# adj's transfers issued by GpSimd with int32 turned into bf16 on the way, six landing buffers, in a two-layer graph attention kernel

## The chip, the cores and the metric

The kernel runs on one core of a Trainium2 chip. The metric is the device time of one execution in microseconds, smaller is better. The kernel before takes 689.53 us, the median of two runs (687.53 and 691.53).

## The reference

x is 4096 x 64, adj is 4096 x 4096 in int32 with values 0 and 1 (64 MB, the only large input). Two attention layers follow each other, each over the same mask adj, and each inside a residual and a layer norm over the 64 features:

```python
# layer 0: rows are x, columns are entity_embs (4096 x 64)
scores = (Wh @ a1)[:, None] + (We @ a2)[None, :]
e = jnp.where(scores > 0, scores, ALPHA * scores)
e = jnp.where(adj > 0, e, NEG_BIG)
attention = jax.nn.softmax(e, axis=1)
h_prime = attention @ entity_embs + item_embs        # then elu
x = _layernorm(x + elu(h_prime), axis=-1)
# layer 1: the same form with wh = x @ weight_w on both sides, slope 0.01
e = (wh @ a_src)[:, None] + (wh @ a_dst)[None, :]
scores = jnp.where(edge_index > 0, leaky_relu(e), NEG_INF)
out = jax.nn.softmax(scores, axis=1) @ wh + bias
x = _layernorm(x + out, axis=-1)
```

Only whether an element of adj is positive counts.

## The kernel before

**Mask.** adj is read once, in layer 0, in 64 halves: half H is the left or right 2048 columns of row tile H // 2 (128 rows), 1 MB in int32. A half lands in one of three buffers `adj_in[:, H % AB, :]` and is converted into the fp8 tile `v`, which stays in the on-chip memory for both layers. ScalarE converts the tiles in `ACT_TILES` (0 to 3, 4, 6, 8, 10, 20, 24) with a Tanh (L494, `convert`); VectorE converts the others with a comparison (L676, `compare`). The semaphores `tanh_done` and `compared` count them, and `wait_v` waits for one.

**Chunks.** Each layer goes over its 32 row tiles in five chunks of 4, 8, 8, 8 and 4 tiles; C = 0 to 4 is layer 0. In a chunk there are 32 steps J, one for each block of 128 columns: TensorE turns the mask block onto the scores with the diagonal matrices D (L921), VectorE (L780) or ScalarE (L593) adds the clipped scores from `S_row`, ScalarE takes the exponential (L601), TensorE sums (L882, L889). Between the steps VectorE does the next chunk's preparation: row maxima of v times u (L697, four pieces a tile), the diagonals at J = 30, and the conversions. `halves_at(C, J)` says which halves of chunk C + 1 are converted in step J; the first ten halves (`AHEAD`) are converted by ScalarE before chunk 0.

**Setup.** Before chunk 0, X (the rows of x, issued by ScalarE) and VE (entity_embs, issued by SP) land, each 1 MB. GpSimd multiplies X by the first vector (L451), VectorE multiplies VE by the second (L637), and VectorE sums both over the features (L638, L640). Then come the extremes over all rows (L645 to L648), an all-reduce over the partitions on GpSimd (L447), scalars, and u, spread to all partitions by VectorE, TensorE and ScalarE. The row of S goes out to memory and comes back by three transfers that GpSimd issues (L455, L458). The name L464 stands for a small subtraction on the weights of layer 1, L466 for two copies behind it.

**Epilogue.** The end of chunk C (normalising, ELU, layer norm, the scores for layer 1) runs during chunk C + 1. For all but the last chunk of a layer it is on GpSimd (L374 to L411, 17 steps), with reciprocals and reductions by VectorE at J = 7, 13, 17 and 21 in between: `rden`, `tot1` (L730), `tot2` (L734), then the two score sums.

**Queues.** SP issues the loads of W0, the vectors, VE, then all 64 halves of adj (L296): half H waits until half H - 3 is converted. Between them it stores the u and S rows of the chunk before and loads the next chunk's S row. GpSimd's queue holds no adj transfer.

Of the kernel before, what the change touches and what calls it, by code (L numbers as in the profile page):

```python
# [1 line left out]

# [12 lines left out]
P = 128  # L15
# [11 lines left out]
def build(nc, x, adj, E, W0, a0, W1, a1, bias, out):  # L27
# [17 lines left out]
    ACT_TILES = {rt for tiles in BY_ACT for rt in range(JT)[tiles]}  # L45
    AHEAD = 2 * (WIDTHS[0][0] + 1)
    EARLY_J = 10
    SEED_AHEAD = 2
# [4 lines left out]
    ZB = 3  # L53
    AB = 3
    BANK = 512
# [6 lines left out]
    with ExitStack() as ctx:  # L62
        def sb(name, shape, dt=F32):
            return ctx.enter_context(nc.sbuf_tensor(name, shape, dt))
# [5 lines left out]
        v_bytes = v[:, :, :].bitcast(I8)  # L70
        adj_in = sb("adj_in", [P, AB, HALF], I32)
        u_row = sb("u_row", [P, N], BF16)
# [219 lines left out]
        def _(sp):  # L292
            def load_half(H):
                if H >= AB:
                    wait_v(sp, H - AB)
                sp.dma_start(adj_in[:, H % AB, :], adj[H // 2 * P:(H // 2 + 1) * P, H % 2 * HALF:(H % 2 + 1) * HALF])\  # L296
                    .then_inc(adj_landed[H % AB], 16)

            def load_S(C):
# [26 lines left out]
            sp.dma_start(VE[:, :, :], E.rearrange("(n p) f -> p n f", p=P)).then_inc(e_loaded, 16)  # L326
            for H in range(AHEAD):
                load_half(H)
            for C in range(NCH):
                for J in range(JT):  # L330
                    for H in halves_at(C, J):
                        load_half(H)
                if C == NC - 1:
                    sp.wait_ge(max_done, pieces_before(NC))
                    sp.wait_ge(scr_written, written(NC - 2))
                    for c in range(NC - 2):
                        load_u(c)
                    load_S(NC)
                    store_rows(NC - 2)
                    sp.wait_ge(scr_written, written(NC - 1))  # L340
                    load_u(NC - 2)
                    store_rows(NC - 1)
                    sp.wait_ge(scr_written, written(NC))
                    load_S(NC + 1)
                elif 1 <= C < NC:
                    store_rows(C - 1)
                    load_S(C + 1)
                elif NC < C < NCH - 1:
                    load_S(C + 1)
                if C > NC:  # L350
                    store_out(C - 1)
# [3 lines left out]

        def epilogue(eng, ns, link, C, sums=None, squares=None, inverse=None, scores=None):

# [20 lines left out]
            if C in LASTS:  # L378
                reciprocal(C)
            eng.wait_ge(rden_done, C + 1)  # L380
            link(ns.tensor_tensor(h, h, per_row(rden[:, 0:n]), ALU.mult))  # L381
# [3 lines left out]
            if layer(C) == 0:  # L385

                ns.tensor_scalar(tAf, tBf, 0.0, -3.0e38, ALU.min, ALU.max).then_inc(min_done, 1)
                eng.wait_ge(min_done, C + 1)
                link(ns.tensor_tensor(tBf, tBf, tAf, ALU.subtract))
# [8 lines left out]
            if C in LASTS:  # L398
                sums(C)
            eng.wait_ge(tot1_done, C + 1)  # L400
            link(ns.tensor_scalar(mean[:, 0:n], tot1[:, 0:n], -1.0 / F, 0.0, ALU.mult, ALU.add))
            link(ns.tensor_tensor(tBf, tBf, per_row(mean[:, 0:n]), ALU.add))
            ns.tensor_tensor(tAf, tBf, tBf, ALU.mult).then_inc(sq_done, 1)
            (squares if C in LASTS else inverse)(C)
            eng.wait_ge(rstd_done, C + 1)
# [9 lines left out]
        def reciprocal(C):  # L415
            nc.vector.wait_ge(flag_added, C + 1)
            nc.vector.reciprocal(rden[:, 0:R(C)], o[:, 0:R(C), F]).then_inc(rden_done, 1)  # L417
# [3 lines left out]
        def _(pool):  # L421
            link = chain(pool, pool_chain, [0])
            g = nc.gpsimd
            g.memset(identf[:, :], 0.0).then_inc(ident_done, 1)
            g.memset(W1p[:, :], 0.0).then_inc(memsets, 1)
# [5 lines left out]
            for tiles in BY_ACT:  # L431
# [5 lines left out]
            g.affine_select(out=identf[:, :], in_=identf[:, :], compare_op=ALU.not_equal, fill=1.0,  # L437
                            base=0, pattern=[[-1, P]], channel_multiplier=1).then_inc(ident_done, 1)

            def inverse(C):  # L440
# [4 lines left out]
            def extremes(l):  # L445
# [6 lines left out]
                .then_inc(xprod_done, 1)  # L452
            extremes(0)
            pool.wait_ge(rows_saved, 1)
            pool.dma_start(s_scr[0, :].rearrange("(n m) -> n m", m=P), rowsS[:, :]).then_inc(S_first_written, 16)  # L455
# [9 lines left out]
            for half in range(2):  # L465
                g.tensor_copy(W1p[:, half * F1 + F:(half + 1) * F1], identf[:, (half + 1) * F - 1:(half + 1) * F])\  # L466
                    .then_inc(W1p_done, 1)
            for C in range(NCH):
                if C in LASTS:
                    inverse(C)  # L470
                else:
                    epilogue(pool, g, link, C, inverse=inverse)
                if C == NC - 1:
                    extremes(1)
# [480 lines left out]
```

## Time and profile before

| | before |
|---|---|
| median of 2 runs | 689.53 us |
| the profiled execution's own time | 688.35 us |
| its span, first to last instruction | 686.1 us |
| granted TensorE clock, mean | 0.941 |
| busy: VectorE (DVE) | 588.5 us, 86% |
| busy: TensorE (PE) | 522.6 us, 76% |
| busy: ScalarE (ACT) | 518.3 us, 76% |
| busy: GpSimd (POOL) | 169.4 us, 25% |
| moved by the transfers | 76.48 MB, of which SP's queue (q1) 73.58 |

The rows of the section below are from the page of this execution and from views of its trace. A row of a timeline has the start in us, the duration in us, the engine, the line, the operation, what it writes and reads, and in brackets how long the engine stood idle before it and what ended that. q1 is SP's queue of transfers, q10 ScalarE's, q0 GpSimd's. A busy share says how full an engine was, not whether the end depends on it.

### The profile page before, as it was taken

What the parts mean: (1) busy time and instruction counts of PE and PEld (TensorE: products, weight loads), DVE (VectorE), ACT (ScalarE), POOL (GpSimd) and SP (SyncE); (2) the same over time, 40 slices, a digit from 0 to 9 for tenths busy, and PEclk for the clock granted to TensorE, in tenths of its full rate; (3) what the DMA queues carried; (4) which work ended last, traced back from release to release, by engine and by line L of the source; (5) the groups of instructions that cost most, each with busy time, mean ns of one, the idle gap of its engine ahead of it and who ended that gap; (6) DMA issues with size and microseconds to landing.
All of it is one profiled execution on the core that took longest, in us unless ns stands there. A gap on an engine that the chain in (4) does not pass through costs nothing.

```text
span 686.1 us, 14471 instructions
## 1 busy us (share of the span) xinstructions
PE 522.6 (76%) x6005; PEld 229.8 (33%) x6005; DVE 588.5 (86%) x965; ACT 518.3 (76%) x593; POOL 169.4 (25%) x146
## 2 busy tenths in 40 slices
PE   1204787996989869898998704878897978899894
PEld 1002344443434324443454402323333323333341
DVE  1999999999778997888645979999999999798685
ACT  0665997997979978786865604997997989688773
POOL 3030000453006540174048000001310440142150
PEclk9999989998989999999998955999999999999998
DMA  8888785776574744440200000000000000000000
GB/s 185 312 296 340 269 303 204 253 244 237 206 245 134 293 159 185 135 147 29 70 2 2 17 31 1 1 32 2 1 9 32 1 16 1 17 1 17 1 17 9
DMA packets 18633, 76.48 MB, mean 111 GB/s; under 512 B 6552, under 2 KB 8776, under 8 KB 10376
## 3 DMA queue, kind: packets, MB, share of 16 engines
q1 hardware_dynamic: 16520, 73.58, 30.4%
q10 hardware_dynamic: 1792, 1.18, 0.9%
q0 software_dynamic: 256, 0.80, 0.5%
q8 instruction: 47, 0.77, 0.4%
q14 instruction: 18, 0.15, 0.1%
HBM read 74.47 MB, written 1.09 MB: 110 GB/s over the span
## 4 chain that ended last, share of the span: by engine, by line
DVE 28%; PE 14%; issue 4%; ACT 4%; POOL 3%; POOLq 0%; DVEq 0%; ACTq 0%
DVE junk L697 15%; PE acc L882 8%; DVE zps L780 7%; PE zps L921 4%; ACT Pm L601 3%; PE acc L889 1%; DVE D L719 1%; DVE tAB L672 1%; POOL tAB L411 0%; DVE tot L730 0%; DVE tot L734 0%; PE zps L856 0%; POOL rstd L443 0%; POOL tAB L410 0%; POOL tAB L390 0%
## 5 line engine op out<-in xcount | busy, mean ns | idle before, releaser
L601 ACT ACTIVATE Pm<-zps,ebias 128x1024 f32<-128x1024 f32 (+1 forms) x320 | 293.6, 935 | 109.5 <-DVE zps L780 80.6
L697 DVE CUSTOM_DVE_ANT_0 junk<-v,u_row 128x1024 int8<-128x1024 int8 (+2 forms) x256 | 320.9, 1294 | 0.1
L921 PE MATMUL zps<-D,v 128*128 128x128 bf16 x2048 | 175.7, 226 | 50.8 <-DVE D L719 34.7
L780 DVE SCALAR_TENSOR_TENSOR zps<-S_row,tau_col,zps 128x1024 f32<-128x1024 f32 (+1 forms) x136 | 142.1, 1051 | 60.9 <-PE zps L921 58.5
L921 PEld LDWEIGHTS zps<-D,v 128*128 128x128 fp8e4 x2048 | 120.5, 100 | 211.3 <-issue 87.6
L593 ACT ACTIVATE zps<-S_row,ntau_col 128x1024 f32<-128x1024 f32 (+1 forms) x184 | 176.6, 960 | 5.3
L882 PE MATMUL acc<-Pm,VE 128*32 128x512 f32 (+1 forms) x1280 | 153.0, 552 | 16.3 <-ACT tAB L536 8.4
L882 PE MATMUL acc<-Pm,X 128*32 128x512 f32 (+1 forms) x1280 | 145.4, 527 | 23.9 <-ACT Pm L601 17.5
L374 POOL TENSOR_TENSOR tAB<-flag,totW 128x520 f32<-128x520 f32 (+1 forms) x8 | 9.3, 1166 | 331.5 <-issue 196.8
L889 PE MATMUL acc<-Pm,ones 128*32 128x256 f32 (+1 forms) x1280 | 88.7, 351 | 0.0
L889 PEld LDWEIGHTS acc<-Pm,ones 128*32 128x32 f32 x1280 | 43.8, 117 | 75.7 <-issue 66.6
L676 DVE TENSOR_SCALAR v<-adj_in 128x2048 fp8e4<-128x2048 int32 x44 | 61.8, 1405 | 0.0
L494 ACT ACTIVATE v<-adj_in,tanh_bias 128x2048 fp8e4<-128x2048 int32 x20 | 39.5, 1993 | 6.5 <-DMA adj_in<-in_adj 6.5
L882 PEld LDWEIGHTS acc<-Pm,X 128*32 128x32 f32 x1280 | 25.4, 109 | 46.6 <-ACT Pm L601 31.0
L882 PEld LDWEIGHTS acc<-Pm,VE 128*32 128x32 f32 x1280 | 26.1, 111 | 36.5 <-ACT Pm L601 13.4
L442 POOL TENSOR_SCALAR var<-tot 128x8 f32<-128x8 f32 (+1 forms) x10 | 7.4, 738 | 66.0 <-DVE tot L734 66.0
L697 DVE DVE_READ_ACCUMULATOR2_ANT um<- 128x1 f32 x256 | 21.2, 83 | 0.0
L834 PE MATMUL zps<-D,onesb 128*128 128x512 bf16 x9 | 5.3, 605 | 15.6 <-DVE D L725 15.6
L381 POOL TENSOR_TENSOR o<-o,rden 128x512 f32<-128x512 f32 (+1 forms) x8 | 11.0, 1377 | 22.5 <-DVE rden L417 22.5
L443 POOL TENSOR_TENSOR rstd<-var,mhalf 128x8 f32<-128x8 f32 (+1 forms) x10 | 15.8, 1578 | 0.8
L510 ACT ACTIVATE u_row<-zps 128x512 bf16<-128x512 f32 x9 | 5.3, 597 | 12.1 <-PE zps L834 12.1
L377 POOL TENSOR_TENSOR o<-o,tAB 128x520 f32<-128x520 f32 (+1 forms) x8 | 10.4, 1294 | 13.1 <-ACT o L548 6.7
(138 smaller groups left out, 258.7 us busy)
## 6 DMA issues: line engine op xcount, KB each, us to landing
adj_in<-in_adj SPq DMA_DIRECT2D x64, 1024.0 KB, 5.0
S_row<-S_rows_scratch SPq DMA_DIRECT2D x5, 512.0 KB, 3.6
S_row<-S_rows_scratch SPq DMA_DIRECT2D x3, 256.0 KB, 3.3
u_row<-u_row_scratch SPq DMA_DIRECT2D x3, 256.0 KB, 3.5
out<-tAB SPq DMA_DIRECT2D x3, 256.0 KB, 2.6
S_row<-S_rows_scratch POOLq DMA_DIRECT2D x1, 512.0 KB, 10.6
S_row<-S_rows_scratch POOLq DMA_DIRECT2D x1, 256.0 KB, 5.6
out<-tAB SPq DMA_DIRECT2D x2, 128.0 KB, 2.0
```

The costliest lines, as they stand in the source:

```text
L377: ns.tensor_tensor(o[:, 0:n, :], o[:, 0:n, :], tA[:, 0:n, :], ALU.add).then_inc(flag_added, 1)
L381: link(ns.tensor_tensor(h, h, per_row(rden[:, 0:n]), ALU.mult))
L443: g.tensor_tensor(rstd[:, 0:R(C)], var[:, 0:R(C)], mhalf[:, 0:R(C)], ALU.pow).then_inc(rstd_done, 1)
L494: a.activation(v[:, H // 2, H % 2 * HALF:(H % 2 + 1) * HALF], adj_in[:, H % AB, :], ACT.Tanh, bias=tanh_bias[:, :], scale=40.0, saturate=F ...
L593: a.activation(zps[:, buf("step", n), 0:R(C) * P], S_row[:, C % 2, 0:R(C) * P], ACT.Relu, bias=ntau_col[:, n % JT:n % JT + 1]).then_inc(se ...
L601: a.activation(Pm[:, k % PB, 0:R(C) * P], zps[:, buf("step", k), 0:R(C) * P], ACT.Exp, bias=ebias[:, int(seeded(k)), J:J + 1])\
L676: d.tensor_scalar(v[:, H // 2, H % 2 * HALF:(H % 2 + 1) * HALF], adj_in[:, H % AB, :], 0.0, 0.5, ALU.is_gt, ALU.subtract, saturate=False). ...
L697: d.tensor_tensor_reduce(out=junk[:, at % 2, 0:cols.stop - cols.start], in0=v_bytes[:, rt, cols], in1=u_row[:, cols], scale=1.0, scalar=-3 ...
L780: d.scalar_tensor_tensor(z, S_row[:, C % 2, 0:R(C) * P], tau_col[:, J:J + 1], z, ALU.max, ALU.add).then_inc(z_done, 1)
L882: last = t.matmul(acc[s * F + f:s * F + f + G, 0, 0:w], V[:, f:f + G], Pm[:, k % PB, s * w:(s + 1) * w], start=first, stop=end)
L889: last = t.matmul(acc[q * G:(q + 1) * G, 1, 0:w], ones[:, :], Pm[:, k % PB, q * w:(q + 1) * w], start=first, stop=end)
L921: last = t.matmul(zps[:, buf("step", k), r * P:(r + 1) * P], v[:, chunks[C][1] + r, J * P:(J + 1) * P], D[:, C % 2, r, :], start=(r * P % ...
```

## The change

SP no longer loads adj. GpSimd issues the 64 halves, and the landing buffers are bf16, so that each transfer turns int32 into bf16 on the way; there are six buffers of half the bytes each, and half H waits until half H - 6 is converted. The conversions of ScalarE and VectorE are the same instructions at the same places in their programs, with a bf16 input.

The places of the loads on GpSimd are written out: six right after the constants, three after the first all-reduce, those up to the end of chunk 1's tiles behind the setup's last copies, and for chunks 2 to 4 a number given by `PRE` ahead of the epilogue, four inside it (`between`), and the rest behind it.

```diff
--- before.py
+++ after.py
@@ -1,4 +1,5 @@
 from contextlib import ExitStack
+from itertools import islice
 
 import concourse.bass as bass
 from concourse import mybir
@@ -44,6 +45,7 @@
     BY_ACT = (slice(0, 4), slice(4, 12, 2), slice(20, 28, 4))
     ACT_TILES = {rt for tiles in BY_ACT for rt in range(JT)[tiles]}
     AHEAD = 2 * (WIDTHS[0][0] + 1)
+    PRE = (0, 10, 10, 4)
     EARLY_J = 10
     SEED_AHEAD = 2
     LAG = 2
@@ -51,7 +53,7 @@
     GT = 4
     PB = 3
     ZB = 3
-    AB = 3
+    AB = 6
     BANK = 512
     FIRSTS = (0, NC)
     LASTS = (NC - 1, NCH - 1)
@@ -68,7 +70,8 @@
 
         v = sb("v", [P, JT, N], FP8)
         v_bytes = v[:, :, :].bitcast(I8)
-        adj_in = sb("adj_in", [P, AB, HALF], I32)
+
+        adj_in = sb("adj_in", [P, AB, HALF], BF16)
         u_row = sb("u_row", [P, N], BF16)
         S_row = sb("S_row", [P, 2, CW])
         Pm = sb("Pm", [P, PB, CW])
@@ -290,12 +293,6 @@
 
         @block.sync
         def _(sp):
-            def load_half(H):
-                if H >= AB:
-                    wait_v(sp, H - AB)
-                sp.dma_start(adj_in[:, H % AB, :], adj[H // 2 * P:(H // 2 + 1) * P, H % 2 * HALF:(H % 2 + 1) * HALF])\
-                    .then_inc(adj_landed[H % AB], 16)
-
             def load_S(C):
                 if C >= 2:
                     sp.wait_ge(z_done, JT * (C - 1) - seeds(JT * (C - 1)))
@@ -324,12 +321,7 @@
             for k in range(2):
                 sp.dma_start(acol[:, k:k + 1], a0[k * F:(k + 1) * F, :]).then_inc(w_loaded, 16)
             sp.dma_start(VE[:, :, :], E.rearrange("(n p) f -> p n f", p=P)).then_inc(e_loaded, 16)
-            for H in range(AHEAD):
-                load_half(H)
             for C in range(NCH):
-                for J in range(JT):
-                    for H in halves_at(C, J):
-                        load_half(H)
                 if C == NC - 1:
                     sp.wait_ge(max_done, pieces_before(NC))
                     sp.wait_ge(scr_written, written(NC - 2))
@@ -353,7 +345,7 @@
             sp.wait_ge(out_written, stored(NCH - 1))
 
 
-        def epilogue(eng, ns, link, C, sums=None, squares=None, inverse=None, scores=None):
+        def epilogue(eng, ns, link, C, sums=None, squares=None, inverse=None, scores=None, between=None):
 
 
             n = R(C)
@@ -377,6 +369,8 @@
             ns.tensor_tensor(o[:, 0:n, :], o[:, 0:n, :], tA[:, 0:n, :], ALU.add).then_inc(flag_added, 1)
             if C in LASTS:
                 reciprocal(C)
+            if between:
+                between()
             eng.wait_ge(rden_done, C + 1)
             link(ns.tensor_tensor(h, h, per_row(rden[:, 0:n]), ALU.mult))
             if C == 0:
@@ -385,6 +379,8 @@
             if layer(C) == 0:
 
                 ns.tensor_scalar(tAf, tBf, 0.0, -3.0e38, ALU.min, ALU.max).then_inc(min_done, 1)
+                if between:
+                    between()
                 eng.wait_ge(min_done, C + 1)
                 link(ns.tensor_tensor(tBf, tBf, tAf, ALU.subtract))
                 link(ns.tensor_tensor(tBf, tBf, xs, ALU.add))
@@ -397,10 +393,14 @@
                 ns.tensor_tensor(tBf, tBf, per_feature(bias_bc[:, :]), ALU.add).then_inc(y_done, 1)
             if C in LASTS:
                 sums(C)
+            if between:
+                between()
             eng.wait_ge(tot1_done, C + 1)
             link(ns.tensor_scalar(mean[:, 0:n], tot1[:, 0:n], -1.0 / F, 0.0, ALU.mult, ALU.add))
             link(ns.tensor_tensor(tBf, tBf, per_row(mean[:, 0:n]), ALU.add))
             ns.tensor_tensor(tAf, tBf, tBf, ALU.mult).then_inc(sq_done, 1)
+            if between:
+                between()
             (squares if C in LASTS else inverse)(C)
             eng.wait_ge(rstd_done, C + 1)
             ns.tensor_tensor(xs if layer(C) == 0 else tBf, tBf, per_row(rstd[:, 0:n]), ALU.mult).then_inc(new_done, 1)
@@ -421,6 +421,13 @@
         def _(pool):
             link = chain(pool, pool_chain, [0])
             g = nc.gpsimd
+
+            def load_half(H):
+                if H >= AB:
+                    wait_v(pool, H - AB)
+                pool.dma_start(adj_in[:, H % AB, :], adj[H // 2 * P:(H // 2 + 1) * P, H % 2 * HALF:(H % 2 + 1) * HALF])\
+                    .then_inc(adj_landed[H % AB], 16)
+
             g.memset(identf[:, :], 0.0).then_inc(ident_done, 1)
             g.memset(W1p[:, :], 0.0).then_inc(memsets, 1)
             g.memset(totW[:, F:F1], float(N)).then_inc(memsets, 1)
@@ -436,6 +443,8 @@
             pool.wait_ge(ident_done, 1)
             g.affine_select(out=identf[:, :], in_=identf[:, :], compare_op=ALU.not_equal, fill=1.0,
                             base=0, pattern=[[-1, P]], channel_multiplier=1).then_inc(ident_done, 1)
+            for H in range(AB):
+                load_half(H)
 
             def inverse(C):
                 pool.wait_ge(tot2_done, C + 1)
@@ -451,6 +460,8 @@
             g.tensor_tensor(xprod, X[:, :, 0:F], wbc[:, 0, :].unsqueeze(1).broadcast_to([P, JT, F]), ALU.mult)\
                 .then_inc(xprod_done, 1)
             extremes(0)
+            for H in range(AB, AB + SETUP_AT):
+                load_half(H)
             pool.wait_ge(rows_saved, 1)
             pool.dma_start(s_scr[0, :].rearrange("(n m) -> n m", m=P), rowsS[:, :]).then_inc(S_first_written, 16)
             pool.wait_ge(S_first_written, 16)
@@ -465,9 +476,18 @@
             for half in range(2):
                 g.tensor_copy(W1p[:, half * F1 + F:(half + 1) * F1], identf[:, (half + 1) * F - 1:(half + 1) * F])\
                     .then_inc(W1p_done, 1)
+            for H in range(AB + SETUP_AT, 2 * WIDTHS[0][0] + 2 * WIDTHS[0][1]):
+                load_half(H)
             for C in range(NCH):
                 if C in LASTS:
                     inverse(C)
+                elif C + 2 < NC:
+                    todo = iter(range(2 * chunks[C + 2][1], 2 * (chunks[C + 2][1] + R(C + 2))))
+                    for H in islice(todo, PRE[C + 1]):
+                        load_half(H)
+                    epilogue(pool, g, link, C, inverse=inverse, between=lambda: load_half(next(todo)))
+                    for H in todo:
+                        load_half(H)
                 else:
                     epilogue(pool, g, link, C, inverse=inverse)
                 if C == NC - 1:
```

The setup on GpSimd before. `ISA` at L447 and L464 is a change of the engine's code; `g<-ext` is the all-reduce.

```order
L451 TENSOR_TENSOR S_row<-X,wbc 128x2048 [waits x_loaded,wbc_saved]
L447 ISA
L447 ISA g<-ext 128x3 [waits ext_done]
L455 DMA S_rows_scratch<-rowsS 32x128 [waits rows_saved]
L458 DMA S_row<-S_rows_scratch 128x512 [waits S_first_written]
L458 DMA S_row<-S_rows_scratch 128x1024
L464 ISA
L464 TENSOR_TENSOR W1p<-W1p,W_first 63x64 [waits W1p_loaded,memsets]
```

The same place on GpSimd now (L460 was L451, L456 was L447, L475 was L464).

```order
L428 DMA adj_in<-in_adj 128x2048 x6
L460 TENSOR_TENSOR S_row<-X,wbc 128x2048 [waits x_loaded,wbc_saved]
L456 ISA
L456 ISA g<-ext 128x3 [waits ext_done]
L428 DMA adj_in<-in_adj 128x2048 [waits tanh_done] x3
L466 DMA S_rows_scratch<-rowsS 32x128 [waits rows_saved]
L469 DMA S_row<-S_rows_scratch 128x512 [waits S_first_written]
L469 DMA S_row<-S_rows_scratch 128x1024
L475 ISA
L475 TENSOR_TENSOR W1p<-W1p,W_first 63x64 [waits W1p_loaded,memsets]
L477 COPY W1p<-identf 128x1 [waits pool_chain]
L477 COPY W1p<-identf 128x1
```

Six halves stand ahead of the product over X, three between the all-reduce and the S rows, and 25 more follow the last copy.

GpSimd now, in the epilogue of chunk 0 (during chunk 1), from the multiplication by the reciprocal to the loads behind it.

```order
L375 TENSOR_TENSOR o<-o,rden 128x4x64 [waits rden_done]
L378 TENSOR_TENSOR tAB<-o,X 128x256 [waits x_loaded,pool_chain]
L381 TENSOR_SCALAR tAB<-tAB 128x4x64 [waits pool_chain]
L428 DMA adj_in<-in_adj 128x2048 [waits compared]
L385 TENSOR_TENSOR tAB<-tAB 128x256 [waits min_done]
L386 TENSOR_TENSOR tAB<-tAB,X 128x256 [waits pool_chain]
L388 TENSOR_SCALAR o<-o 128x4x64 [waits elu_done,pool_chain]
L389 TENSOR_TENSOR tAB<-tAB,o 128x256 [waits pool_chain]
L428 DMA adj_in<-in_adj 128x2048 [waits compared]
L399 TENSOR_SCALAR mean<-tot 128x4 [waits tot1_done]
```

The arithmetic steps are those of before in their order; before, no transfer stood between them. The numbers of a line differ from before's by the lines that the change adds (L389 was L393).

## Rows read from the trace of the kernel before

**Rows 1.** The page, part 1: busy us (share of the span) and instructions of each engine.

```profile
PE 522.6 (76%) x6005; PEld 229.8 (33%) x6005; DVE 588.5 (86%) x965; ACT 518.3 (76%) x593; POOL 169.4 (25%) x146
```

**Rows 2.** Busy us by stretch, its columns named in the first line.

```profile
core 0: us, PE busy (x) PEld busy (x) DVE busy (x) ACT busy (x) POOL busy (x), PEclk, DMA share, GB/s
...
56.00:112.00 56.00, 41.19 (x604) 21.97 (x604) 54.18 (x92) 50.04 (x68) 0.00 (x0) 0.91 0.80 287
...
260.00:330.00 70.00, 65.42 (x770) 29.42 (x772) 58.40 (x82) 54.25 (x58) 25.14 (x17) 0.98 0.31 110
```

**Rows 3.** The tile adj_in: duration ns min/median/max; waits; issue to landing.

```profile
L676 DVE TENSOR_SCALAR v<-adj_in x44: 1209/1224/2201, 56.2 to 327.2; 128x2048 fp8e4<-128x2048 int32 x44
...
  DMA adj_in<-in_adj: 6.5, 4
...
DMA to landing us min/median/max: 4.7/5.0/14.5
```

**Rows 4.** Timeline of the setup: start us, us, engine, line, op, [idle before <-releaser].

```profile
13.13 4.15 POOL L451 TENSOR_TENSOR S_row<-X,wbc 128x2048 f32<-128x2048 f32 x1 [10.57 <-DMA X<-in_x]
16.18 3.25 DVE L637 TENSOR_TENSOR Pm<-VE,wbc 128x2048 f32<-128x2048 f32 x1 [7.37 <-DMA VE<-in_L_gnn_entity_embs]
...
21.78 2.29 DVE L640 TENSOR_REDUCE s_col<-S_row 128x32 f32<-128x2048 f32 x1
...
24.77 0.17 DVE L648 TENSOR_SCALAR ext<-ext 128x2 f32<-128x2 f32 x1
...
25.28 0.38 POOL L447 PARTITION_ALL_REDUCE g<-ext  x1 [8.00 <-DVE ext L648]
```

**Rows 5.** Transfers by window: 7:11, 16:22, 42:45 and 13.5:15; queue: packets, MB, share.

```profile
DMA packets 854, 0.87 MB, mean 218 GB/s; under 512 B 1, under 2 KB 854, under 8 KB 854
...
q1 hardware_dynamic: 343, 2.55, 102.1%
...
q1 hardware_dynamic: 113, 0.85, 68.2%
q0 software_dynamic: 103, 0.41, 33.9%
...
q1 hardware_dynamic: 183, 0.26, 80.5%
q10 hardware_dynamic: 451, 0.10, 45.9%
```

**Rows 6.** The page, part 6: issues, KB each, median us from issue to landing.

```profile
S_row<-S_rows_scratch POOLq DMA_DIRECT2D x1, 512.0 KB, 10.6
```

**Rows 7.** Timeline and waits of GpSimd around its two changes of code.

```profile
35.61 1.12 POOL L458 DMA_DIRECT2D S_row<-S_rows_scratch  x2 [1.43 <-DMA S_rows_scratch<-rowsS]
47.05 1.90 POOL L464 TENSOR_TENSOR W1p<-W1p,W_first 63x64 f32<-63x64 f32 x2 [10.32 <-issue]
49.02 2.20 POOL L466 COPY W1p<-identf 128x1 f32<-128x1 f32 x2
...
POOL g L447 <- issue: 6.1, 1, 6.1
...
POOL W1p L464 <- issue: 10.3, 1, 10.3
```

**Rows 8.** Timeline of VectorE: its first conversion.

```profile
56.20 1.22 DVE L676 TENSOR_SCALAR v<-adj_in 128x2048 fp8e4<-128x2048 int32 x1
```

**Rows 9.** Timelines of chunks 2 and 3: GpSimd's last step, VectorE's steps.

```profile
245.41 2.15 POOL L411 TENSOR_TENSOR tAB<-X,wbc 128x512 f32<-128x512 f32 x1
...
253.64 1.22 DVE L676 TENSOR_SCALAR v<-adj_in 128x2048 fp8e4<-128x2048 int32 x1
...
302.47 0.69 DVE L730 TENSOR_REDUCE tot<-tAB 128x8 f32<-128x512 f32 x1 [1.78 <-POOL tAB L393]
```

**Rows 10.** Timeline of VectorE: first diagonals; a conversion beside a step of GpSimd.

```profile
53.95 0.74 DVE L719 TENSOR_SCALAR D<-identb,g 128x128 bf16<-128x128 bf16 x4
...
213.21 2.06 DVE L676 TENSOR_SCALAR v<-adj_in 128x2048 fp8e4<-128x2048 int32 x1
```

## The prediction

> **What bounds the kernel now.** I read the page's busy times first: VectorE 588.5 us of 686.1, TensorE and ScalarE both near 520 [rows 1]. The change touches only layer 0, where adj is read, so the next view is the windows. Chunk 0 (56 to 112 us) has VectorE busy 54.18 of 56 us; chunk 3 (260 to 330) is TensorE's, 65.42 of 70, with VectorE at 58.40 [rows 2]. The tile view of adj_in then tells who waits for the transfers: only ScalarE, 6.5 us in four waits; no VectorE conversion ever waits for one. A transfer lands 5.0 us after its issue, three are in flight, and a conversion on VectorE takes 1224 ns [rows 3]. So the wait that more buffers could shorten costs 6.5 us on an engine that is not the bound. Where adj matters to the end is the setup: until about 56 us every later step hangs on one chain, X and VE landing, the products and sums over them, the extremes, the all-reduce on GpSimd, then u, the first row maxima and the first diagonals. Any delay in it moves the whole run.
>
> **The sum, part by part.** It stands against the profiled execution's 688.35 us (span 686.1), 1.2 us below the median of 689.53.
>
> *Conversions, 44 on VectorE and 20 on ScalarE: 0.* 1224 ns for 2048 elements [rows 3] is about half of what VectorE takes over as many in a sum, 2.29 us [rows 4], so an int32 input already goes at a doubled rate. The output stays fp8. No row shows a bf16 input with an fp8 output; the bounds are 0 and, if the growing part halved, a gain. The fixed part is at most that of a 128-element step, 0.74/4 = 0.19 us [rows 10], so a halved conversion would take 0.19 + 1.03/2 = 0.71 us, and 44 x 0.52 = 22.7 us would go. I take 0, since the doubled rate is there already and the output, which is the narrow side, stays as it is. The Trainium skill ("DVE: opcode table, instruction layouts, handler registers and perf-mode slots", Perf-mode slots) says that four elements a cycle need source and destination both of 2 bytes, and that an fp8 stream keeps a one-source step at two: by that rule the term is 0.
>
> *ScalarE's 6.5 us of waits: 0.* They go, but VectorE's chain of row maxima runs beside them.
>
> *The setup: +5.4.* Before, SP's queue carried VE and behind it, first in first out, adj; X was on ScalarE's queue. Now GpSimd issues six halves right after its constants, before it waits for X. They are on a queue of their own and share the DMA engines with X and VE, where before only X and VE shared. The volumes: a half at the rate seen with adj alone (2.55 MB in 6 us, 425 GB/s [rows 5]) is 1.05/425 = 2.47 us; X and VE together, 2.1 MB at 0.87 MB in 4 us = 218 GB/s [rows 5], are 9.6 us. So 6 x 2.47 + 9.6 = 24.4 us of work from about 4.5 us on: all is moved at 28.9.
> How two queues share is read from two rows. In 42:45 the S rows (4 KB packets, GpSimd's queue) pass 103 packets while adj (8 KB) passes 113: one for one. In 13.5:15 the small weight loads pass 451 small packets against 183 of VE: small packets go in groups [rows 5]. X's and VE's packets are of 1 KB (854 for 0.87 MB [rows 5]), and four of them would take about as long as one of adj's, so I take equal shares of time. X starts about 4.6, shares with adj till VE starts at 7, and gets 1.2 of its 4.8 us; the other 3.6 take 10.8 at a third: 17.8, landed 18.5, where it was 13.13 [rows 4]. VE has 3.6 by then and needs 2.4 more: 20.2, landed 20.8, was 16.18 [rows 4]. The product over VE (L637) took 3.25 us, 1.1 of them beside GpSimd's product over X (L451, till 17.28), so about 2.2 when alone. Now L451 runs 18.5 to 22.65, L637 ends about 24.9, the two sums of 2.29 each [rows 4] at 29.5, against 24.07: +5.4.
> GpSimd has a second path to the same point. In front of the all-reduce it changes its code. That alone took 6.1 us in the second all-reduce; behind the S rows it took 10.3 us, and L464 began at 47.05, 0.2 us after the S rows landed (the second issued about 36.2, 10.6 us to landing [rows 6, 7]). I read this as: the change of code waits until GpSimd's own transfers have landed. The six halves land near 29.8, so the all-reduce can start at 30.1, against 30.3 by the first path: both give +5. Below, the bound is 0 (X and VE pass first); above, one packet each: rival 2.
>
> *Chunk 0's halves: +0.5.* Halves 9 and on are queued on GpSimd behind the S rows, the second change of code and L464, L466. In before's times (all now +5.4): halves 6 to 8 are issued from 25.7 and occupy 7.4 us, till about 34.6; the S rows, alone behind them, land near 42; 37.8 + 6.1 = 43.9 for the code; 1.90 + 2.20 us of steps [rows 7]: half 9 issued at 48, landed 53.6, half 10 at 56.1. VectorE converts half 10 at 56.20 [rows 8]. Just in time: 0 to 2.
>
> *Halves behind an epilogue: +0.5.* The last two halves of chunks 2 and 3 are issued only after GpSimd's last epilogue step. In chunk 2 this is 245.41 + 2.15 = 247.56, and half 54 is converted at 253.64 [rows 9]: 6.1 us for 0.56 of issuing [rows 7] and 5.0 of landing [rows 3]. 0 to 4.
>
> *Issues inside the epilogue: +1.0.* Each of 64 now costs GpSimd 0.56 us. In chunk 3 VectorE waited for GpSimd's L393 1.78 us already [rows 9]; two issues ahead of it add 1.1, less what TensorE's bound absorbs. 0 to 3. In the others GpSimd has waits of its own that take them in.
>
> *SP's queue: 0*; what remains on it waits for the chunk, not for SP.
>
> Sum: 5.4 + 0.5 + 0.5 + 1.0 = 7.4, so 695.8 beside 688.35, and with the 1.2 to the median **697**. 2% here (13.8 us, so 675.7 and 703.3) is about what a measurement can tell from no change.
>
> **Rivals.**
> 1. *The conversion itself speeds up* (ends below before). If VectorE pairs 16-bit inputs whatever the output, 22.7 us go in layer 0, where it is the bound, and 7.4 come: 688.35 - 22.7 + 7.4 = 673. It decides once a conversion is under about 1.06 us (7.4/44 = 0.17 less). Against it: nothing but the input changed. 0.10.
> 2. *One packet each.* X's and VE's 1 KB packets then wait for an adj packet each, and all three end at 28.9, landed 29.4. L451 till 33.6, L637 till 35.8, sums till 40.4: +16.3 instead of 5.4, 707 to 708. For it the 103 to 113; against it the 451 to 183. 0.12.
> 3. *The conversion on the way slows the transfer.* No row shows one. At 3.7 us a half the setup ends at 22.2 + 9.6 + 4.5 + 1.2 = 37.5 instead of 25.28, +12, in all about 705. At 4.94 the setup is +20, and 15 halves need 74 us in a chunk 0 that leaves 54; the chunks after it gain nothing back: some +30 more, 738. It decides from about 3.7 us. 0.19, around 720.
> 4. *Issuing collides with VectorE.* VectorE's conversion took 2.06 us instead of 1.22 beside a GpSimd step [rows 10], so two engines do hold each other up. If each of 44 conversions met one issue: 44 x 0.56 = 24.6, 721. Against it: a load is released by the end of a conversion, so it is issued while VectorE does something else. 0.05. The Trainium skill ("SBUF — State Buffer", Summary: rules for kernel authors) says that GpSimd's descriptor writing is starved while VectorE runs in a two-port mode, and advises the other queues; by it the delay falls on the transfer, at most 1.2 us each, which six buffers cover except for half 54.
> 5. *The setup takes the transfers in.* X and VE pass first, the all-reduce does not wait: 689 to 691. 0.10.
>
> **How the numbers follow.** The forecast has 0.44 (693 to 702). Faster by over 2%: rival 1 with what it lacks at its edge, 0.08. Slower by over 2%: rivals 2, 3, 4, 0.36. The rest is 0.56. The range 684 to 728 leaves out rival 1 (0.10) and the upper third of rival 3 (0.06).
>
> **What would show it.** VE's landing near 21 us and X's near 18.5 (both under 17: rival 5; both near 29: rival 2). The all-reduce near 30, with its idle time ahead ended by "issue" if the change of code waits. Conversions at 1.22 us (0.7: rival 1). Between two landings in a row 2.5 us (3.7 or more: rival 3). VectorE's first diagonals 5 to 7 us later than 53.95 [rows 10], and the distance from there to the end grown by 2 us at most. Wrong would be the forecast if VectorE waits for adj in chunks 0 to 2 for more than 5 us in all.

## The result: 702.5 us where 687.4 was, and the profile after

The changed kernel takes 702.46 us (median of 11 runs, 701.05 to 706.28), the kernel before 687.43 us (10 runs beside them): ratio 1.020, interval [1.016, 1.024]. The forecast was 697 with 684 to 728 around it. The profiled execution took 701.05 us, its span is 699.2 against 686.1, so 13.1 us are to be found.

The page of the changed kernel: the busy times and the two main queues.

```profile
PE 517.2 (74%) x6005; PEld 227.6 (33%) x6005; DVE 587.5 (84%) x965; ACT 517.5 (74%) x593; POOL 205.8 (29%) x210
...
q0 software_dynamic: 9472, 34.36, 26.9%
q1 hardware_dynamic: 7304, 6.46, 3.1%
```

Beside [rows 1] no engine but GpSimd has become busier; its 64 issues of adj take 40.2 us. VectorE, TensorE and ScalarE do no more work than before, so the 13 us are time in which they stand idle. The view of the tile adj_in (in each line: duration in ns, least, median and most, then the first and last start in us) says that they are not in the conversions nor in a wait for adj:

```profile
L428 POOL DMA_DIRECT2D adj_in<-in_adj x64: 527/546/1477, 2.5 to 322.2; - x64
L696 DVE TENSOR_SCALAR v<-adj_in x44: 1211/1225/2201, 72.4 to 341.4; 128x2048 fp8e4<-128x2048 bf16 x44
L514 ACT ACTIVATE v<-adj_in,tanh_bias x20: 1986/1990/2005, 25.0 to 245.0; 128x2048 fp8e4<-128x2048 bf16 x20
...
  ACT v L514: 9.8, 1
  DVE v L696: 1.5, 1
...
DMA to landing us min/median/max: 5.0/6.9/19.3
```

A conversion takes 1225 ns with a bf16 input, 1224 with int32 [rows 3]. VectorE waits for adj once, 1.5 us. But its first conversion, at 56.20 before [rows 8], starts at 72.4. The loss is in the setup. The timeline of GpSimd there:

```profile
2.52 3.53 POOL L428 DMA_DIRECT2D adj_in<-in_adj  x6
28.16 6.08 POOL L460 TENSOR_TENSOR S_row<-X,wbc 128x2048 f32<-128x2048 f32 x1 [22.11 <-DMA X<-in_x]
39.88 0.38 POOL L456 PARTITION_ALL_REDUCE g<-ext  x1 [5.65 <-issue]
40.15 1.82 POOL L428 DMA_DIRECT2D adj_in<-in_adj  x3
47.94 0.55 POOL L466 DMA_DIRECT2D S_rows_scratch<-rowsS  x1 [5.96 <-DVE rowsS L773]
50.81 1.10 POOL L469 DMA_DIRECT2D S_row<-S_rows_scratch  x2 [2.32 <-DMA S_rows_scratch<-rowsS]
60.41 1.99 POOL L475 TENSOR_TENSOR W1p<-W1p,W_first 63x64 f32<-63x64 f32 x2 [8.51 <-issue]
```

and VectorE's, the products and sums of [rows 4] now, and the first diagonals and conversion:

```profile
27.93 2.29 DVE L657 TENSOR_TENSOR Pm<-VE,wbc 128x2048 f32<-128x2048 f32 x1 [18.92 <-DMA VE<-in_L_gnn_entity_embs]
30.25 2.29 DVE L658 TENSOR_REDUCE t_col<-Pm 128x32 f32<-128x2048 f32 x1
34.34 2.29 DVE L660 TENSOR_REDUCE s_col<-S_row 128x32 f32<-128x2048 f32 x1 [1.80 <-POOL S_row L460]
...
68.55 0.74 DVE L739 TENSOR_SCALAR D<-identb,g 128x128 bf16<-128x128 bf16 x4
...
72.37 1.23 DVE L696 TENSOR_SCALAR v<-adj_in 128x2048 fp8e4<-128x2048 bf16 x1 [1.47 <-DMA adj_in<-in_adj]
```

The sum in these rows. X's product starts at 28.16 instead of 13.13: +15.0. It takes 6.08 us instead of 4.15, as VectorE's product over VE, which started 0.2 us ahead of it, now lies beside it: +1.9. (In e1 below only VectorE's sum lies beside it, and it takes 4.15 again.) GpSimd then changes its code while VectorE sums, and the all-reduce comes 5.65 us behind the product, where it was 8.00 us behind it and waited for VectorE's sums [rows 4]: -2.3. 15.0 + 1.9 - 2.3 = 14.6: the all-reduce is at 39.88 instead of 25.28. The first diagonals are 14.6 later than in [rows 10] too, the first conversion on VectorE 16.2. Behind the diagonals nothing more is lost: of the 16.2, 13.1 are left at the end. From the first diagonals to the end the changed kernel even takes 1.5 us less than before (630.65 against 632.15), at a mean granted clock of 0.952 against 0.941 over the execution; that the clock gives this 1.5 is not shown.

Why X and VE land 15 and 12 us later stands in the transfers of 10 to 20 us (queue, kind: packets, MB, share of the 16 DMA engines; q0 carries adj, q1 VE, q10 X):

```profile
q0 software_dynamic: 434, 1.58, 78.3%
q1 hardware_dynamic: 435, 0.45, 15.7%
q10 hardware_dynamic: 436, 0.45, 12.5%
```

Each queue passes as many packets as the others: they take turns one for one. An adj packet writes 4 KB from 8 KB read, and adj's fill 78% of the time; X's and VE's are of 1 KB: these two get 0.45 MB each in 10 us, where both together had 0.87 MB in 4 us [rows 5].

### The profile page after: what moved, and what is told of

Read it like the earlier page. It is cut to its first block, busy times and chain, and to the rows that moved or that the text cites. A ratio compares the mean times of both kernels' runs of the same rounds, so it can differ in the third digit from the quotient of the medians.

```text
span 699.2 us, 14471 instructions
## 1 busy us (share of the span) xinstructions
PE 517.2 (74%) x6005; PEld 227.6 (33%) x6005; DVE 587.5 (84%) x965; ACT 517.5 (74%) x593; POOL 205.8 (29%) x210
## 4 chain that ended last, share of the span: by engine, by line
DVE 27%; PE 14%; ACT 4%; issue 4%; POOL 3%; POOLq 0%; DVEq 0%; ACTq 0%
DVE junk L717 15%; PE acc L902 7%; DVE zps L800 7%; PE zps L941 4%; ACT Pm L621 3%; PE acc L909 1%; DVE D L739 1%; DVE tAB L692 1%; DVE tot L750 1%; POOL tAB L411 0%; DVE tot L754 0%; PE zps L876 0%; POOL rstd L452 0%; POOL tAB L386 0%; POOL tAB L385 0%
## 5 line engine op out<-in xcount | busy, mean ns | idle before, releaser
L902 PE MATMUL acc<-Pm,VE 128*32 128x512 f32 (+1 forms) x1280 | 150.0, 542 | 16.8 <-ACT tAB L556 8.4
L428 POOL DMA_DIRECT2D adj_in<-in_adj x64 | 40.2, 636 | 103.5 <-DVE v L696 63.8
L696 DVE TENSOR_SCALAR v<-adj_in 128x2048 fp8e4<-128x2048 bf16 x44 | 61.9, 1407 | 1.5 <-DMA adj_in<-in_adj 1.5
L514 ACT ACTIVATE v<-adj_in,tanh_bias 128x2048 fp8e4<-128x2048 bf16 x20 | 39.2, 1992 | 9.9 <-DMA adj_in<-in_adj 9.8
L451 POOL TENSOR_SCALAR var<-tot 128x8 f32<-128x8 f32 (+1 forms) x10 | 7.4, 735 | 62.4 <-DVE tot L754 62.4
L657 DVE TENSOR_TENSOR Pm<-VE,wbc 128x2048 f32<-128x2048 f32 x1 | 2.3, 2291 | 18.9 <-DMA VE<-in_L_gnn_entity_embs 18.9
```

Source lines behind the costliest of these rows:

```text
L428: pool.dma_start(adj_in[:, H % AB, :], adj[H // 2 * P:(H // 2 + 1) * P, H % 2 * HALF:(H % 2 + 1) * HALF])\
L451: link(g.tensor_scalar(var[:, 0:R(C)], tot2[:, 0:R(C)], 1.0 / F, LN_EPS, ALU.mult, ALU.add))
L514: a.activation(v[:, H // 2, H % 2 * HALF:(H % 2 + 1) * HALF], adj_in[:, H % AB, :], ACT.Tanh, bias=tanh_bias[:, :], scale=40.0, saturate=F ...
L696: d.tensor_scalar(v[:, H // 2, H % 2 * HALF:(H % 2 + 1) * HALF], adj_in[:, H % AB, :], 0.0, 0.5, ALU.is_gt, ALU.subtract, saturate=False). ...
L902: last = t.matmul(acc[s * F + f:s * F + f + G, 0, 0:w], V[:, f:f + G], Pm[:, k % PB, s * w:(s + 1) * w], start=first, stop=end)
```

## The experiments

The theory (A): the whole loss is that six halves go ahead of X and VE on another queue and take their turns packet by packet, and neither conversion nor GpSimd's queue costs anything by itself. Rivals: the conversion on the way slows what runs beside it; the change of code waits for GpSimd's own transfers; the steady stage pays too. All ratios are to runs of the kernel before on the same chip. "Diagonals" is how much later than in before's trace VectorE's first diagonals start, "end" how much later the span ends.

**The six halves later.** Both start from the changed kernel.

```diff
-            for H in range(AB):            # right after the constants
-                load_half(H)
...
+            pool.wait_ge(e_loaded, 16)     # behind GpSimd's product over X
+            for H in range(AB):
+                load_half(H)
```

> The changed kernel, with GpSimd's first six halves issued behind its product over X and behind VE's landing, ahead of the all-reduce. Theory 1 (transfers of adj pass packet for packet with X's and VE's, and GpSimd's change of code waits until its own transfers have landed): X lands near 13.1 and VE near 16.2 as in the kernel before, the six halves run from about 18.8 at 2.57 us each and land by 34 to 35, the all-reduce starts 0.2 us after that, +10 on before's 25.28, and the kernel takes 696 to 699 us. Theory 2 (only the sharing; the change of code takes its 6.1 us and waits for nothing): the all-reduce starts near 27, and the kernel takes 688 to 691. Theory 3 (the setup's share is a coincidence and the loss lies in issuing from GpSimd and in the conversion on the way): about 702 as the changed kernel.

Measured: 698.41 us, ratio 1.012 [1.004, 1.021]. GpSimd's timeline:

```profile
15.47 4.15 POOL L458 TENSOR_TENSOR S_row<-X,wbc 128x2048 f32<-128x2048 f32 x1 [12.91 <-DMA X<-in_x]
32.46 0.38 POOL L454 PARTITION_ALL_REDUCE g<-ext  x1 [9.36 <-issue]
...
54.74 2.53 POOL L476 TENSOR_TENSOR W1p<-W1p,W_first 63x64 f32<-63x64 f32 x2 [8.37 <-issue]
```

X's product is back at 15.5 (before 13.13; of the 2.3 more see v3). The change of code lasted 9.36 us, but ended at 32.5, while the sixth half landed near 37: it does not wait for GpSimd's own transfers. So the total lies in the 696 to 699 of theory 1, but not by theory 1's wait: the all-reduce came 7.2 us later than before, where it had 10. It is longer than the 5.65 of the changed kernel, though, where no half was in flight. Diagonals +7.2, and VectorE then waits 3.8 us for half 10.

The second: halves 0 to 2 behind VE, 3 to 5 behind the all-reduce, 6 to 8 behind the S rows.

> The changed kernel with all the same work, in another order on GpSimd: halves 0 to 2 behind the product over X and VE's landing, halves 3 to 5 behind the all-reduce, halves 6 to 8 behind the S rows. Theory 1 (sharing by packets and a change of code that waits for GpSimd's transfers): the three halves land near 26.5 to 27.5, the all-reduce starts at about 27.5, +2; half 9 is issued near 50 and lands near 55, so chunk 0 begins up to 1 us later still; 688 to 691 us. Theory 2 (no wait in the change of code): all-reduce at 25.3, 686 to 689. Theory 3 (the loss is not in the setup): about 702.

Measured: 697.28 us, 1.011 [1.003, 1.019], where 688 to 691 were expected, a miss; diagonals +5.6. The first change of code took 9.47 us with only three halves beside it, and the second is now the longer one, with VectorE's wait for half 10 at 4.7 us:

```profile
57.77 0.74 POOL L478 TENSOR_TENSOR W1p<-W1p,W_first 63x64 f32<-63x64 f32 x2 [12.99 <-issue]
```

So moving the halves away from X and VE moves them into the code changes, and the last ones behind them.

**Long rows.** The changed kernel with X and VE loaded as 32 consecutive rows a partition, one run of 8 KB, in place of every 128th row. With it one of X's memsets moves, and X's load waits for the memsets. The volume and the instructions behind are the same, but the values stand in other places, so the output is not the reference's.

```diff
-            act.dma_start(X[:, :, 0:F], x.rearrange("(n p) f -> p n f", p=P))...
+            act.wait_ge(memsets, 12)
+            act.dma_start(X[:, :, :].rearrange("p n f -> p (n f)")[:, 0:JT * F], x.rearrange("(p n) f -> p (n f)", p=P))...
...                                    # VE's load on SP in the same way
```

> The changed kernel with X and VE loaded as 128 long rows of 8 KB each instead of rows of 256 B, so that the values stand in other places and the output is not the reference's; volume, order and every instruction behind are the same. If sharing is one packet for one packet, X and VE now need 8 packets of 8 KB per engine instead of 64 of 1 KB, pass with the first one or two halves and land near 13 to 15 instead of 28; six halves and both land by 4.3 + 15.4 + 5 = 25, the all-reduce starts near 25 to 26, and the kernel takes 688 to 691 us. If the engines share by time or by bytes and 28 us came from the volume ahead, X and VE land near 20 and the kernel takes 694 to 698.

Measured: 687.69 us, 0.999 [0.995, 1.003]: all 15 us are gone with six halves still ahead.

```profile
13.83 4.16 POOL L460 TENSOR_TENSOR S_row<-X,wbc 128x2048 f32<-128x2048 f32 x1 [7.75 <-DMA X<-in_x]
24.60 0.38 POOL L456 PARTITION_ALL_REDUCE g<-ext  x1 [6.62 <-issue]
```

The control is the kernel before with the same two loads:

> The kernel before with X and VE loaded as 128 rows of 8 KB, as in the run of the changed kernel with long rows; the values stand in other places and the output is not the reference's. It is the control for that run: X and VE need about 5 us of transfer instead of 9.7, land near 9 and 10, the all-reduce can come near 22 to 23 (GpSimd's product, then 5.7 us of code) instead of 25.3, and the kernel takes 684 to 686. The changed kernel with long rows took 687.7; if this one is at 685, issuing from GpSimd with conversion costs 2 to 3 us beside what X and VE lose, and if it is at 687.5, nothing.

Measured: 689.09 us, 1.004 [1.002, 1.006], where 684 to 686 were expected, a miss. X's product starts at 13.52 only, as X, on ScalarE's queue, now alternates with adj's packets (135 to 145 from 9.5 to 13.5 us); the code change in front of the all-reduce lasts 9.16 us and puts that at 26.84. The long rows alone bring nothing, so the 15 us that came back in e4 are the price of the short packets beside adj. Apart from it the change costs nothing that these intervals, 1 to 3 us to each side, can tell.

**Three ahead, with and without the conversion.** e5 is the changed kernel with halves 0 to 2 at the start and 3 to 8 behind the all-reduce (`range(SETUP_AT)` for `range(AB)`). g1 is the kernel before (int32, three buffers), with halves 0 to 2 issued by GpSimd right after its constants, the others by SP as before.

```diff
+            for H in range(AB):            # g1, GpSimd, after the constants; SP starts at half 3
+                pool.dma_start(adj_in[:, H % AB, :], adj[...]).then_inc(adj_first[H % AB], 16)
```

> The changed kernel with three halves ahead of X's product instead of six; halves 3 to 8 follow behind the all-reduce. If X and VE pay for what stands ahead of them packet by packet, half as many halves cost half as much: everything is moved at 4.3 + 3 x 2.57 + 9.6 = 21.6, X and VE land near 21.5 instead of 28, the all-reduce comes near 33 instead of 39.9, and the kernel takes 694 to 697. If the delay were fixed by GpSimd's queue being in use at all, X and VE would stay near 28 and the time near 702.

> The kernel before (int32, three buffers, VectorE and ScalarE reading int32), with only halves 0 to 2 issued by GpSimd right after its constants, without a conversion on the way; all others stay on SP's queue behind VE. Theory A (the place and the queue cost, not the conversion on the way): X and VE land near 21 as in the run with three halves ahead and conversion, and the kernel takes 693 to 699. Theory B (it is the conversion on the way that holds X and VE up): they land near 13 and 16 as before, and the time is 687 to 689.

Measured: e5 702.58 us, 1.022 [1.019, 1.025]; g1 699.10, 1.018 [1.014, 1.021]. X's product in e5 and in g1:

```profile
22.32 6.09 POOL L460 TENSOR_TENSOR S_row<-X,wbc 128x2048 f32<-128x2048 f32 x1 [17.86 <-DMA X<-in_x]
```

```profile
23.17 6.23 POOL L455 TENSOR_TENSOR S_row<-X,wbc 128x2048 f32<-128x2048 f32 x1 [18.73 <-DMA X<-in_x]
```

Plain int32 halves on GpSimd's queue delay X by 10.0 us, converting ones by 9.2: the place and the queue do it, not the conversion. Three halves fewer ahead give back 5.8 us at the all-reduce (34.07), near the 33 that was expected. But e5's total was a miss: it is no faster than with six ahead. Its row of S is stored behind six halves on GpSimd's own queue:

```profile
52.77 1.10 POOL L469 DMA_DIRECT2D S_row<-S_rows_scratch  x2 [10.09 <-DMA S_rows_scratch<-rowsS]
62.15 0.71 POOL L475 TENSOR_TENSOR W1p<-W1p,W_first 63x64 f32<-63x64 f32 x2 [8.28 <-issue]
```

10.09 us where it was 2.32, then half 9 behind it and behind the code change: VectorE waits 6.0 us for half 10, and what the all-reduce gained is lost in chunk 0.

**How many buffers are needed.** The kernel before with `AB = 2`.

> The kernel before (transfers issued by SP, int32) with two landing buffers instead of three. If the number of buffers does not bound (conversions come about 4 us apart and a transfer lands in 5.0 us), chunks 0 to 3 lose nothing or little and the time is within 3 us of before's 687. If three buffers were just enough, each conversion waits for its transfer and the kernel is 10 us or more slower, and then six buffers might have had something to give.

Measured: 696.53 us, 1.011 [1.008, 1.015]. That is more than the 3 us that were expected at most, a miss: ScalarE's waits for adj are 17.3 us in 9, where they were 6.5, and VectorE's conversions, which waited for none before, wait 5.5 us in 7. The third buffer is worth 9 us, nearly all of it before and in chunk 0: the first diagonals are 2.6 us later than before, those of chunk 1 7.8, the end 8.2. Six buffers, in e4 and v3, bring nothing over before's three, so three were enough. Four int32 buffers weren't tried.

**A shorter setup.** v1 is the kernel before with both products on VectorE and the four loads of `acol` on GpSimd's queue.

> A candidate to beat both: the kernel before, adj on SP's queue, with the four loads of the 64-element vectors moved to GpSimd's queue, so that X and VE start some 2 us earlier, and both products on VectorE, so that GpSimd changes its code ahead of time. X and VE share the engines from about 3 us and land near 12.5; four VectorE steps of 2.29 us end near 21.7 against 24.07; the all-reduce comes near 22.8 against 25.3: 684.5 to 686 (ratio 0.996). If the setup chain is bound by something else (the weights' product with the vectors landing later), nothing changes, 687.

Measured: 687.29 us, 1.001 [0.999, 1.003], no gain where 684.5 to 686 were expected, a miss: `acol` landed at 11.88 instead of 4.95, wbc followed at 15.32 instead of 8.39, and that used up what the other order gave. v2 leaves the loads and moves only X's product to VectorE, ahead of VE's:

```diff
-            g.tensor_tensor(xprod, X[:, :, 0:F], ...)          # GpSimd, and its two waits
...
+            dve.wait_ge(x_loaded, 16)
+            link(d.tensor_tensor(xprod, X[:, :, 0:F], ...))    # then s_col, VE's product, t_col
```

> The kernel before (int32, SP's queue, three buffers), with one edit: the product over X is made by VectorE instead of GpSimd, and first, with its sum behind it, then VE's product and sum; all loads stay where they are. X lands at 13.1 as before; VectorE: product 2.2 us alone, sum 2.3, so to 17.6; VE has landed at 16.2, product and sum to 22.1, against 24.07. GpSimd has nothing to do before the all-reduce and changes its code early. Theory A (the setup's chain is the start of everything, so what it gains reaches the end): all-reduce at 23.3 instead of 25.3, first diagonals -2, end -1.5 to -2, so ratio 0.997 to 0.998. Rival B (adj's halves or ScalarE's conversions are what chunk 0 waits for, so a shorter chain gains nothing): the diagonals -2, but VectorE then waits for half 10 (now ready just in time) or for ScalarE, and the end moves by less than 0.5.

v3 is the changed kernel with that setup, and its halves placed by what the runs above had shown:

```diff
+            g.partition_all_reduce(early_g[:, :], early_in[:, :], P, ...)   # after the constants
+            pool.wait_ge(x_loaded, 16)
+            pool.wait_ge(e_loaded, 16)
+            for H in range(SETUP_AT): load_half(H)      # 0 to 2; 3 to 5 behind the all-reduce
...
+            for H in range(AB, 2 * AB): load_half(H)    # behind the S rows, ahead of L482
```

> The changed kernel (bf16 on the way, GpSimd's queue, six buffers) with the setup of v2_x_on_dve and with its first twelve halves put where they should disturb nothing: GpSimd makes a small all-reduce over constants right after its constants, so that its change of code is over before the transfers; then it waits for X and VE, issues halves 0 to 2, makes the real all-reduce, issues 3 to 5, the S rows, then halves 6 to 11, and only then the subtraction and copies on layer 1's weights. Theory A (all of the change's cost is the order in which its first transfers, the small rows and the code changes stand on GpSimd, nothing is lost in the steady stage): X and VE land at 13 and 16 as before, all-reduce at 23.3, half 10 issued near 41 and landed near 53, no wait of VectorE over 1.5 us; end within 1 us of v2_x_on_dve, 685 to 688, ratio 0.996 to 1.0. Rival B (GpSimd's queue and its issuing or the conversion on the way costs something in the steady stage too): the distance from the first diagonals to the end is over 2 us longer than before, 690 or more. Rival C (a GpSimd operation's change of code is lengthened by transfers wherever it stands): the real all-reduce waits although the small one went ahead.

Measured: v2 685.70 us, 0.999 [0.995, 1.003]; v3 688.23 us, 1.000 [0.997, 1.003]. v2's all-reduce is at 23.31 and its diagonals at -2.0, as forecast, and its profiled run ends 3.7 us sooner; but its 12 runs lie from 683.5 to 693.3, and the interval doesn't tell it from before. GpSimd in v3:

```profile
8.22 0.38 POOL L451 PARTITION_ALL_REDUCE early_g<-early_in  x1 [5.64 <-issue]
15.81 1.95 POOL L431 DMA_DIRECT2D adj_in<-in_adj  x3 [7.20 <-DMA X<-in_x]
25.54 0.37 POOL L465 PARTITION_ALL_REDUCE g<-ext  x1 [7.78 <-DVE ext L676]
...
52.70 0.70 POOL L482 TENSOR_TENSOR W1p<-W1p,W_first 63x64 f32<-63x64 f32 x2 [11.80 <-issue]
```

The real all-reduce waits for VectorE and for no code, with halves 0 to 2 issued ahead of it: rival C falls. The second change of code, 11.8 us, has nothing urgent behind it any more, and VectorE's first conversion starts at 56.37 without a wait. From the diagonals (+0.2) to the end (-0.6) the changed queue costs nothing, where rival B had over 2 us: it falls. What is missing to v2 is X: its product starts at 15.30 instead of 13.05, and the all-reduce is 2.2 later than v2's. VE lands sooner (9.5 us after its issue, 12.7 before) and X later (11.9, 9.9 before). The order of issue goes with it: in v3, as in the changed kernel, VE is issued at 3.05 and X at 3.34, in before X at 3.07 and VE at 3.37, and from 4 to 7 us the earlier one passes nearly alone (VE's queue 507 packets to 76 in v3, X's 497 to 81 in before). No run changes that order by itself, so the cause is likely, not shown. No version beat the kernel before by more than its interval.

## Why the prediction was right and wrong

The kernel became slower, as forecast, and 702.46 lies in the range; the size did not hold: +7.4 was forecast, +12.7 came in the profiled execution, +15.0 in the medians. That the range held is owed to its width and to the weight given to the rivals, as the step that carried most of the sum failed.

- **What bounds it**: right. No wait on adj was worth buffers. ScalarE's waits are 9.8 us now, more than its 6.5, and VectorE's own wait is 1.5. The reading "only ScalarE, 6.5 us" left out one more wait, 15.7 us ahead of ScalarE's first conversion; it is 20.4 now, and VectorE doesn't feel that either.
- **Conversions, 0**: right, 1225 ns against 1224. The rule of the Trainium skill ("DVE: opcode table, instruction layouts, handler registers and perf-mode slots", Perf-mode slots) that an fp8 stream keeps a one-source step at two elements a cycle gave the same, and the trace agrees.
- **The setup, +5.4: the step that failed; +14.6.** The sum took equal shares of *time* between queues. They alternate packet for packet (434, 435, 436), which was rival 2's mechanism, put at 0.12. The evidence for that was there: the 103 to 113 of [rows 5] was one for one. The 451 to 183 that was set against it were small loads' packets of 0.10 MB / 451 = 0.2 KB; they did not take turns one for one, and that was carried over to packets of 1 KB, for which no row spoke. With one for one, rival 2 had X and VE landed at 29.4; they were used at 28.16 and 27.93. Its +16.3 was 1.7 too much: 1.2 of that is the landing, the rest lies between the landing and the all-reduce, where it had two products one behind the other and then the sums, and the trace has the product over X with VectorE's beside it (6.08 us) and then the change of code (5.65). Next time the working is this: packets ahead times packets' length, not bytes.
- **"The change of code waits until GpSimd's own transfers have landed"**: wrong, and it didn't matter here. In the changed kernel no half was in flight by then, and it took 5.65 us; e1 ended it 5 us before the landing. The sign that the prediction had named for it, an all-reduce whose idle time is ended by "issue", came all the same, since the change began only when the late product had ended. The second change, which [rows 7] had ending 0.2 us behind the S rows, ended 4 us behind them in the changed kernel (issued by 51.9, landed within 4.3 us, L475 at 60.41). What [rows 7] showed was a longer change beside transfers, not a wait for them.
- **Half 9 and 10, +0.5**: 1.5 measured, within its 0 to 2.
- **Half 54, +0.5, and the issues inside the epilogue, +1.0**: 0. VectorE doesn't wait for any later half, and its waits for GpSimd's sums' input (`tot`) are 4.8 us as before; v3 has the same queue in the steady stage and ends with before.
- **To the median, +1.2**: the other way. The median of before over ten runs was 687.43, 0.9 *below* its profiled execution, not above it as the two runs shown had it; after's is 1.4 above.
- **Rival 3**, the slower transfer, 0.19: falls. Halves in a row moved 2.82 MB in 14 us (66 to 80 us), 0.524 MB each, so 2.6 us a half against 2.47; it would have decided from 3.7.
- **Rival 4**, issuing beside VectorE, 0.05: falls. Issues take 546 ns and conversions 1225 in the median; the longest conversion, 2201, is as long before [rows 3]. The Trainium skill's rule ("SBUF — State Buffer", Summary: rules for kernel authors) that GpSimd's descriptor writing is starved beside VectorE's two-port modes would lengthen issue to landing: its least is 5.0 us against 4.7, its median 6.9 against 5.0, and no run tells whether that is starvation or queueing behind other halves. It cost nothing at the end.
- **Rivals 1 and 5**: fall, as conversions took 1225 ns and X's product came 15.0 us later.

What stays open: why a change of code lasts longer beside adj's transfers. Beside X's and VE's short packets it did not: v3's early one took 5.64 us with 0.79 MB of them passing. That a fetch of the code takes turns with the packets, as X's do, would fit, but no row shows such a fetch, and it was not tested.

## What to carry to other kernels

Ask of every bulk transfer moved to another queue which short-row load then runs beside it: here two queues took turns by packet, and a 1 KB packet then waited for the 4 or 8 KB one ahead of it. Issue the small loads on which the first result hangs alone, or give them long rows, and start the bulk once they have landed. On the queue of an engine that also computes, the place of each issue is a place in three orders at once: its transfers, its own instructions, and its changes of code; v3, which also moves X's product to VectorE and adds an early all-reduce, shows that all three can be put right, and then the move is free, but also that it brought nothing, as no wait on adj had been on the path.

## What the runs showed of the hardware

The change of GpSimd's code in front of the first all-reduce took 5.64 to 5.66 us with no half of adj in flight (the changed kernel, e5, v3), 6.62 to 9.47 with some (e4, g1, b3, e1, e2); in front of the second all-reduce, long after adj, it took 5.8 to 6.2 in all runs. The change back took 8.2 to 8.5 us in e4, e5, e1 and the changed kernel, where only the S rows were moving, and 10.1 to 13.0 in the other runs, where adj was. An int32 half turned into bf16 on the way lands 5.0 us after its issue at the least, where a plain one took 4.7, and halves in a row take 2.6 us each, beside 2.47 for plain ones. A load on ScalarE's queue behind X held ScalarE's issue for 16.6 us in the changed kernel:

```profile
4.19 16.60 ACTq L505 DMA_DIRECT2D W1d<-in_L_gnn_weight_w  x1
```

Before, it was 3.98 us. ScalarE's first conversion so began at 25.04, though half 0 had landed at 8.1 (issued at 2.5, 5.6 us to landing): its idle time of 20.4 us was ended by "issue", not by adj. It cost nothing at the end, as VectorE's row maxima began at 48.29 without a wait for ScalarE's halves.
